# Own chunk scaled with the others, sums of squares on GpSimd, and a reordered last group in a fused Mamba-2 block on eight cores

### What is the reference?

```python
h = x * rsqrt(mean(x * x, -1) + EPS) * norm_w                  # x: (2, 512, 512)
proj = einsum('bsd,od->bso', h, in_proj_w)                     # gate 8192, hBC 8192+2*8*128, dt 128
hBC = silu(causal_conv(hBC, conv_w, conv_b))                   # 4 taps
hid, B, C = ...                                                # 128 heads of 64; 8 groups, state 128
dt = softplus(dt + dt_bias);  A = -exp(A_log)
hid_dt = hid * dt[..., None];  Ac = A * dt                     # chunks of 128 tokens
M = einsum('bcihn,bcjhn->bcijh', Ch, Bh) * exp(segsum(Ac))
Y_diag = einsum('bcijh,bcjhp->bcihp', M, hc)                   # within the chunk
Y_off = ...                                                    # from the earlier chunks
yg = (Y_diag + Y_off + Dp * hid) * silu(gate)
ygr = yg in 8 groups of 1024 channels
ygr = ygr * rsqrt(mean(ygr * ygr, -1) + EPS) * gnorm_w
x = layernorm(x + (x + ygr @ out_proj_w.T))
x = layernorm(x + x @ kernel + bias + lora(x))
```

### What does the change do?

1. The fourth factor in the table that `take_hidden` multiplies with was one and is now dt. The own chunk comes out of VectorE already scaled, and GpSimd's `own_inputs` with its buffer `hc` and its signal `hcs` is gone.
2. The sum over eight tiles of squares was one reduction on VectorE (slot 7), and is now three additions on GpSimd (slot 8). The TensorE product that sums over channels stands behind the first projection of the group after, instead of behind the last one of the same group; the normalising factor follows one tile later.
3. Two high parts of output weights that VectorE made in the last group go to ScalarE, and VectorE's last product of decays with C*B goes to GpSimd. The orders of TensorE, VectorE and ScalarE behind the last projection differ.
4. In groups 1 to 6 ScalarE makes the first high part of the next gate weights before the squares and high parts of y of its tile, not behind them.

```diff
-F_ONE, F_DT, F_CS = PRE, PRE + 1, PRE + 2
+F_DT, F_CS, F_ONE = PRE, PRE + 1, PRE + 2
...
         @block.tensor
             def within(g, h):
                 pe.wait_ge(mm, 2 * g + h + 1)
-                pe.wait_ge(hcs, 2 * g + h + 1)
+                pe.wait_ge(hev, g * CT + (h + 1) * CT // 2)
...
-                                           hc[:, k * HD:(k + 1) * HD], dec[:, k * P:(k + 1) * P],
+                                           hown[:, k * HD:(k + 1) * HD], dec[:, k * P:(k + 1) * P],
...
                     if g > 0 or t > 1:
                         project(1 + g * NT + t)
-                    if t == NT - 1 and g > 0:
-                        sum_channels(g - 1)
+                    if (t == 0 and g > 1) or (t == NT - 1 and g == LAST):
+                        sum_channels(g - 2 if t == 0 else g - 1)
...
-            turn_hidden(LAST, NT - 2)
             project_out(LAST - 1, 2)
             within(LAST, 0)
+            turn_hidden(LAST, NT - 2)
             project_out(LAST - 1, 3)
             turn_hidden(LAST, NT - 1)
             turn_gate(LAST, 0)
...
         @block.scalar
-                    if g == LAST and t == NT - 1:
-                        conv_silu(n - 1)
                     if n > 2:
                         conv_last(n)
...
-                    if t == NT - 1 and g < LAST:
+                    if t == NT - 1:
                         conv_silu(n - 1)
...
+                    if t == NT + GATE_SPLIT[0] and g < LAST:
+                        split_gate((g + 1) * KD)
...
                     if g > 0:
                         own_part(g - 1, t)
...
-                    if g < LAST and t - NT in GATE_SPLIT:
-                        split_gate((g + 1) * KD + GATE_SPLIT.index(t - NT))
...
+                    if t == 7 and g == LAST:
+                        split_out(NG * NPAIR - 1)
+                    if t == 8 and g == LAST:
+                        split_out(g * NPAIR - 1)
                     if t == 8:
                         decay(g, 0)
                         decay(g, 1)
...
         @block.vector
-                if slot == 7:
-                    sum_tiles(g)
...
                     if t == NT - 1 and g == LAST:
-
-                        split_out(g * NPAIR - 1)
                         times_cb(g, 0)
+                        scale_across(g, 0)
                         take_hidden(g, t - 2)
-                        scale_across(g, 0)
-                        times_cb(g, 1)
-                        shift_mean(g - 1)
...
-                    if t == 8 and g == LAST:
-                        split_end()
             take_hidden(LAST, NT - 2)
+            shift_mean(LAST - 1)
             add_within(LAST, 0)
+            take_hidden(LAST, NT - 1)
             add_parts(LAST, 0)
-            take_hidden(LAST, NT - 1)
             apply_gate(LAST, 0)
             add_out(LAST - 1)
+            scale_across(LAST, 1)
             y_lo(LAST, 0)
-            scale_across(LAST, 1)
             add_within(LAST, 1)
...
         @block.gpsimd
+            def sum_squares(g):
+
+                s = sg[:, g % 2, :]
+                pool.wait_ge(sq, 2 * g + 2)
+                G.tensor_tensor(s[:, 0:HALF], s[:, 0:HALF], s[:, HALF:], ALU.add).then_inc(fold4, 1)
+                pool.wait_ge(fold4, g + 1)
+                G.tensor_tensor(s[:, 0:2 * P], s[:, 0:2 * P], s[:, 2 * P:4 * P], ALU.add).then_inc(fold2, 1)
+                pool.wait_ge(fold2, g + 1)
+                need(pool, gones, g)
+                G.tensor_tensor(sqs[:, 0, :], s[:, 0:P], s[:, P:2 * P], ALU.add).then_inc(red, 1)
...
                 if slot == 4:
                     add_parts(g, 1)
+                if slot == 8:
+                    sum_squares(g)
...
-                    if t == 2 and g > 0:
-                        own_inputs(g - 1, 1)
                     if n > 1:
                         tile_lo(n + 3)
-                    if t == 0 and g > 1:
+                    if t == 1 and g > 1:
                         norm_factor(g - 2)
-                    if t == 8:
-                        own_inputs(g, 0)
...
+            pool.wait_ge(dex, 2 * NG)
+            pool.wait_ge(cbd, NG)
+            pool.wait_ge(mm, 2 * NG - 1)
+            G.tensor_tensor(dec[:, HH * P:].rearrange("p (h n) -> p h n", h=HH),
+                            dec[:, HH * P:].rearrange("p (h n) -> p h n", h=HH),
+                            cbm[:, :].unsqueeze(1).to_broadcast([P, HH, P]), ALU.mult).then_inc(mm, 1)
             out_lo(NG * NPAIR - 1)
             norm_factor(LAST - 1)
             out_lo(LAST * NPAIR)
-            own_inputs(LAST, 1)
             out_lo(LAST * NPAIR + 1)
             out_lo(LAST * NPAIR + 2)
```

More of the change, by code:

```diff
@@ L174, in build @@
         ld_last = [sem(f"ld_last{i}") for i in range(2)]
-        end_hi, end_lo, fold, half_sum = (sem(n) for n in "end_hi end_lo fold half_sum".split())
+        end_hi, end_lo, fold, half_sum, fold4, fold2 = (
+            sem(n) for n in "end_hi end_lo fold half_sum fold4 fold2".split())
         wc_hi, wc_lo, wg_hi, wg_lo, wo_hi, wo_lo = (
@@ L184, in build @@
             sem(n) for n in "gate_a gate_b sgd_a sgd_b yoff ydiag".split())
-        hcs, dhs, zos, ys, z2, ygs, sq = (sem(n) for n in "hcs dhs zos ys z2 ygs sq".split())
+        dhs, zos, ys, z2, ygs, sq = (sem(n) for n in "dhs zos ys z2 ygs sq".split())
         red, gones, gsum, rgs, yt, yhi, ylo, outp, accs = (
@@ L224, in y_bank @@
             if g == LAST:
-                return bank[0] if h == 0 else bank[6 - part]
+                return bank[0] if h == 0 else bank[6] if part == 0 else bank[2 + (NG * NTURN - 2) % 2]
             return bank[6 + h]
@@ L484, in turn_gate @@
                 else:
-                    pe.wait_ge(accs, LAST)
+                    pe.wait_ge(hev, NG * CT - 1)
                 for j in y_tiles(g, h, part):
@@ L497, in sum_channels @@
                 if g < LAST:
-                    pe.wait_ge(taps, (g + 1) * NT + NT - 2)
+                    pe.wait_ge(taps, (g + 2) * NT - 2)
                 else:
@@ L679, in split_out @@
             def split_out(q):
-                if q == NG * NPAIR - 2:
+                hi = end_hi if q == NG * NPAIR - 1 else wo_hi
+                if q == NG * NPAIR - 1:
+                    act.wait_ge(ld_last[1], 16)
+                    act.wait_ge(gate_a, NG)
+                elif q == NG * NPAIR - 2:
                     act.wait_ge(ld_last[0], 16)
@@ L686, in split_out @@
                     need(act, outp, q - 1)
-                nc.scalar.copy(out_weights(woh, wch, wgh, q), raw_out(q)).then_inc(wo_hi, 1)
+                nc.scalar.copy(out_weights(woh, wch, wgh, q), raw_out(q)).then_inc(hi, 1)
             def conv_last(n):
@@ L832, in _ @@
                         split_tile(n + 3)
-                    if t == NT - 1 and g < LAST:
+                    if t == NT - 1:
                         conv_silu(n - 1)
-                        if g > 0:
+                        if 0 < g < LAST:
                             split_out((g - 1) * NPAIR + NPAIR - 1)
@@ L860, in _ @@
                         decay(g, 1)
-            act.wait_ge(wo_hi, LAST * NPAIR)
             split_out(LAST * NPAIR)
@@ L901, in take_hidden @@
                 need(dve, yoff, 2 * (g - 1) + h + 1)
-                need(dve, hcs, 2 * (g - 1) + h + 1)
+                need(dve, ydiag, 2 * (g - 1) + h + 1)
                 if g == 0 and t == NT - 2:
@@ L990, in add_out @@
                                        in1=acc[:, :], op0=ALU.mult, op1=ALU.add).then_inc(accs, 1)
[L992 to L1004, removed]
             def own_part(g, slot):
@@ L1198, in out_lo @@
                                 ).then_inc(lo, 1)
[L1200 to L1208, removed]
             def add_parts(g, h):
```

### What did one profiled run look like?

One profiled execution on the slowest core, in us unless ns is written; L12 is line 12 of the kernel. 1 busy time (PEld: TensorE's weight loads), 2 busy tenths in 40 slices (PEclk: granted clock), 3 DMA queues, 4 the chain that ended last, 5 costly groups with the idle time before them and its releaser, 6 DMA issues.

```text
span 470.7 us, 7356 instructions; the slowest of 8 cores (467.6 to 470.7 us)
## 1 busy us (share of the span) xinstructions
PE 444.4 (94%) x2492; PEld 363.4 (77%) x2492; DVE 356.3 (76%) x533; ACT 319.9 (68%) x546; POOL 320.6 (68%) x211
## 2 busy tenths in 40 slices
PE   7988999999999999999999999999999999999694
PEld 5656778887888878886888878887888778888581
DVE  2694699669975798669976898669966898579852
ACT  4557578658965786668965796668766796578410
POOL 5528355766795679776795669577785679566831
PEclk9998999999999999999999999999999999999799
DMA  7926943366456744455436644555336644641100
GB/s 191 320 84 226 280 142 129 113 217 179 127 157 224 173 140 155 157 150 189 134 114 225 180 135 156 202 148 178 122 114 204 175 157 157 222 114 46 46 22 23
DMA packets 33045, 73.26 MB, mean 156 GB/s; under 512 B 3472, under 2 KB 12064, under 8 KB 31600
## 3 DMA queue, kind: packets, MB, share of 16 engines
q1 hardware_dynamic: 32592, 72.18, 50.0%
q10 hardware_dynamic: 288, 0.52, 0.4%
q0 software_dynamic: 128, 0.09, 0.2%
HBM read 72.38 MB, written 0.39 MB: 155 GB/s over the span
## 4 chain that ended last, share of the span: by engine, by line
PE 66%; DVE 18%; issue 5%; ACT 5%; DMA 2%; POOL 2%; SPq 1%; POOLq 0%; DVEq 0%; ACTq 0%
PE bank L367 15%; PE bank L369 15%; PE bank L368 14%; PE bank L453 9%; DVE dec L924 5%; DVE conv L890 4%; PE bank L421 4%; PE bank L467 3%; DVE sqs L965 3%; DMA rawc<-w_tiles 2%; DVE hd L907 2%; DVE ygl L978 2%; PE bank L488 2%; ACT ygh L754 2%; DVE sg L1059 1%
## 5 line engine op out<-in xcount | busy, mean ns | idle before, releaser
L890 DVE SCALAR_TENSOR_TENSOR conv<-bank,ctab,conv 128x511 f32<-128x511 f32 (+3 forms) x240 | 169.9, 708 | 65.6 <-ACT conv L701 59.9
L1183 POOL TENSOR_TENSOR wcl<-rawc,wch 128x512 fp32r<-128x512 f32 x81 | 116.6, 1440 | 65.2 <-ACT wch L670 55.9
L367 PE MATMUL bank<-hTh,wch 128*128 128x512 f32 (+1 forms) x324 | 128.8, 398 | 5.9 <-POOL wcl L1183 3.8
L369 PE MATMUL bank<-hTh,wcl 128*128 128x512 f32 (+1 forms) x324 | 123.8, 382 | 0.0
L368 PE MATMUL bank<-hTl,wch 128*128 128x512 f32 (+1 forms) x324 | 123.2, 380 | 0.0
L701 ACT ACTIVATE conv<-bank,ctab 128x512 f32<-128x512 f32 x80 | 59.5, 744 | 72.4 <-PE bank L369 72.3
L1196 POOL TENSOR_TENSOR wol<-rawo,woh 128x1024 fp32r<-128x1024 f32 x30 | 76.9, 2562 | 24.6 <-ACT woh L687 21.3
L1190 POOL TENSOR_TENSOR wgl<-rawg,wgh 128x1024 fp32r<-128x1024 f32 x32 | 76.8, 2401 | 23.8 <-ACT wgh L677 21.6
L367 PEld LDWEIGHTS bank<-hTh,wch 128*128 128x128 f32 x324 | 61.4, 189 | 23.5 <-POOL wcl L1183 8.4
L369 PEld LDWEIGHTS bank<-hTh,wcl 128*128 128x128 f32 x324 | 61.3, 189 | 12.4
L368 PEld LDWEIGHTS bank<-hTl,wch 128*128 128x128 f32 x324 | 61.5, 190 | 10.2
(11 more groups left out here) (136 smaller groups left out, 650.8 us busy)
## 6 DMA issues: line engine op xcount, KB each, us to landing
rawc<-w_tiles SPq DMA_DIRECT2D x81, 256.0 KB, 3.8
rawg<-w_gate SPq DMA_DIRECT2D x32, 512.0 KB, 4.1
rawo<-w_out SPq DMA_DIRECT2D x30, 512.0 KB, 4.0
dec<-cs_scr SPq DMA_DIRECT2D x8, 1024.0 KB, 7.7
ecsb<-ecs_scr SPq DMA_DIRECT2D x16, 256.0 KB, 5.9
dec<-lora_a SPq DMA_DIRECT2D x1, 1024.0 KB, 11.0
ysv<-lora_b SPq DMA_DIRECT2D x1, 1024.0 KB, 12.1
weff<-ffn_w SPq DMA_DIRECT2D x1, 1024.0 KB, 7.9
```

The source lines that it names most:

```text
L367: nc.tensor.matmul(out_, wh, xh, start=first, stop=False)
L369: return nc.tensor.matmul(out_, wl, xh, start=False, stop=last)
L890: V.scalar_tensor_tensor(out=o, in0=i, scalar=tab(g, w + TAPS - 1 - s), in1=o, op0=ALU.mult, op1=ALU.add).then_inc(done, 1)
L1183: G.tensor_tensor(wcl[:, m % NW].rearrange("p k n -> p (k n)"), rawc[:, m % NRAW, :], wch[:, m % NW].rearrange("p k n -> p (k n)").bitcast ...
```

### How long did it take before?

| What | Value |
|---|---|
| Time, median of 2 runs | 473.88 us (472.12 to 475.64) |
| Profiled execution: its own time, its span | 472.46 us, 470.7 us |
| TensorE matmul busy | 444.4 us (94%) |
| VectorE, ScalarE, GpSimd busy | 356.3, 319.9, 320.6 us (76, 68, 68%) |
| Chain that ended last | TensorE 66%, VectorE 18%, ScalarE 5%, issue 5% |
| TensorE busy from 70 to 420 us, by 50 us windows | 48.53, 49.56, 48.88, 49.29, 48.85, 48.87, 48.87 us |
| TensorE busy from 420 to 445 us and from 445 to 471 us | 20.38 us, 19.24 us (granted clock 0.94 and 0.89 of full) |
| GpSimd, one addition of 128x512, 128x256, 128x128 | 1.29, 0.73, 0.46 us |
| GpSimd, own inputs (`hc<-hd,tmq`) x16 | 1.04 us each |
| GpSimd, low part of 128x1024 output weights | 2.56 us mean |

### What was expected?

TensorE, busy 94% of the span, was taken to bound the kernel, leaving only idle and low-clock time to win: 473 - 5.5 (middle groups) - 5.5 (last group) = 462 us, range 458.5 to 467.5 us.

### Did it help?

The kernel now needs 2.5% less time.

The kernel after takes 461.16 us (median), the kernel before 473.17 us in the same comparison: ratio 0.9745, 95% interval 0.9707 to 0.9783, 12.0 us less. Now and then an execution of any of these kernels is some per cent longer at a lower granted clock on some cores; ratios go by the others. The profiled execution has a span of 458.2 us (470.7 before).

A forecast was written before the change was run, and what follows sets the result against it.

The forecast's parts named there:

- The middle: 5.5 us forecast: Middle groups: 5.5 us won of 8 us of TensorE's waits for the reduction and for low weights, as GpSimd stays loaded.
- The 8 us of waits: Middle groups: TensorE waits 4.2 us for VectorE's reduction and 3.8 us for low weights.
- should be long done: Behind the next group's first projection: GpSimd's three additions, about 2.5 us, should be done before TensorE's sum over channels.
- The tail: 5.5 us forecast: Last group, with VectorE as the path: up to 7 us won less about 1.5 us given back, so 5.5 us.
- The steps named: Last group: TensorE's waits of 2.4 and 2.1 us nearly vanish; 24 products, 5.49 us, run at full clock.
- What the tail gives back: Last group: ScalarE's two casts of 1.03 us, GpSimd's longer weight queue and its taken-over product cost about 1.5 us.
- The strongest way to the other side: Tail: GpSimd's five pieces, 2.4 us stretched to 3.3 us, hold the last output products; tail wins nothing, about 467.5 us.

### Why the time came out as forecast, and which steps did not

**The main cause.** The kernel became 12.0 us faster (473.17 to 461.16 us, ratio 0.9745). The largest part comes from ScalarE making the first high part of the next gate weights ahead of the squares and high parts of y of tile 6. With that order alone in the kernel before it took 467.0 us against 474.65 us (ratio 0.9827, 0.9784 to 0.9869); taken out of the changed kernel it took 468.19 us (ratio 0.9856). Before, GpSimd's low part of the gate came so late that it ran beside VectorE's subtraction in the decays, which took 3.43 us instead of 1.22 us. That pushed both the tile's low weights (2.29 us at that place) and, by way of VectorE, the reduction of squares, so one late instruction was behind two of TensorE's waits in each of the six middle groups: with ScalarE's order alone the 2.7 us of waits for low weights went there, and those for the reduction fell from 4.2 to 1.1 us. By the Trainium skill, "GPSIMD Engine Reference", Key points, GpSimd shares its SBUF interfaces with VectorE, with contention for VectorE instructions that have two SBUF inputs. The trace agrees (3.43 against 1.22 us), and the reduction, with one input, kept its 2.03 us beside GpSimd's 2.40 us.

**What bounds the kernel.** TensorE was named, busy 94%, with idle time and the low clock as all there was to win. Right: no matmul went (2492 before and after), and TensorE is busy 50.00 of 50 us in the middle groups.

**The middle: 5.5 us forecast, 10.0 us measured** between the first and the last projection (417.75 to 407.75 us, medians of the cores). This is the term that was too small, and its working had three faults. The 8 us of waits that it started from held 1.2 us of the first group, which stayed; 6.9 us were there to win. Then only the idle column was counted: 0.45 + 0.70 = 1.15 us of waits a group, while a group became 52.0 - 50.4 = 1.6 us shorter. A product lasts 0.39 us but the next starts 0.23 us behind it, so an estimate from these rows is 0.16 us of lost overlap for each break, which makes 1.5 us; the rest, 0.1 us a group, is not explained. Last, the two waits were taken as two causes, each with a cure of its own, and discounted for GpSimd's load. They had one cause in the main, and both went entirely: 5.8 of the 6.9 us with ScalarE's order alone, the last 1.1 us with the moved sum (with the reduction put back on VectorE they were there again).

**The moved sum: "should be long done" was wrong.** The sum of squares was to be long done on GpSimd when TensorE asks for it, as its three additions were put at 2.5 us from their durations by themselves. In the middle groups they took 4.4 us (270.19 to 274.56 us), as the second and third run beside VectorE's products of decays (1.60 and 1.32 us instead of 0.73 and 0.46), and were done 0.4 us ahead of TensorE. With the sum moved alone the kernel was slower, 476.43 us, ratio 1.0062 (1.0026 to 1.0099), with a wait of TensorE of 1.1 us a group. That GpSimd loses the own inputs (1.03 us just ahead of it) was rightly seen as what pays for it: with them put back into the changed kernel it took 467.56 us and TensorE waited 3.4 us for the sum, while their removal alone brought nothing (ratio 0.9994). What the sum adds on top of the rest is about 2.2 us of the middle (409.95 us with the reduction put back on VectorE, against 407.75 us).

**The tail: 5.5 us forecast, 2.85 us measured** (38.45 to 35.6 us from the last projection to the end). The steps named did come: TensorE's waits of 2.36 and 2.10 us fell to 0.84 and 0.35 us, and the 24 products on the earlier chunks took 2.94 instead of 5.49 us, with the granted clock at 1.00 on all cores where it had been 0.66 to 0.86 between 435 and 445 us. That is 5.8 us won in these rows (3.3 us of waits and 2.5 us of products), against up to 7 us forecast. What the tail gives back was put at 1.5 us and was 2.7 us, so each of the two terms was 1.2 us off, both the same way. The give-back was looked for at ScalarE's casts and in GpSimd's queue; it was at VectorE's two additions of the parts of y, 2.77 and 2.09 us beside GpSimd's subtractions (0.69 us by themselves), and TensorE waited 2.7 us for the low part of y behind them. The first had been stretched before as well (2.02 us), when TensorE was still in its slow products and did not wait for it: so TensorE lost there a part of what it had won by coming earlier. With most of GpSimd's subtractions there left out, the additions took 0.87 and 0.69 us, the wait 0.2 us and the tail 33.2 us. The reordering is worth about 1.5 us of the tail (37.15 us with the old order, in one profiled execution; the times do not resolve it) and the removed own inputs 1.3 us (36.9 us with them).

**The sum.** 462 us was forecast. That the total came so close is in good part luck: the middle was forecast 4.5 us too small and the tail 2.65 us too large. The strongest way to the other side, that GpSimd's queue of low weights holds the last output products and the tail wins nothing, did not come: TensorE never waited for those weights, though GpSimd's work did cost the tail 2.4 us through VectorE.

### What carries over to other kernels?

Where two engines stretch each other's instructions, look in the timeline at what starts together, and move the late one: here one cast made earlier on a third engine (ScalarE) was worth about 8 us by itself, and load shifted between the two was worth nothing or less by itself. Price work that moves to GpSimd by what VectorE does at that place (0.46 us became 1.32 us), and price a wait on an engine whose instructions overlap above its idle time (1.15 us of idle time here went with 1.6 us). Changes that make room for each other (the own inputs and the sum) have to be judged together: alone they were 0 and 3 us slower, together, in the kernel with the old order of ScalarE and the new tail, the middle was 3.4 us shorter than before.

### What did the runs show of the hardware?

- VectorE on two SBUF inputs beside GpSimd: 128x1024 in 3.43 us (1.22 alone), 128x512 in 2.77 and 2.09 us (0.69 alone). GpSimd beside VectorE: 128x128 in 1.32 us (0.46 alone), 128x256 in 1.60 us (0.73 alone).
- Where the rows show when the partner ended, the instruction that starts second takes the rest of the first one and its own time, less 0.1 to 0.2 us (an estimate from the starts and durations): VectorE's subtraction 2.36 + 1.22 = 3.58 us against 3.43 measured, its addition of 128x512 1.55 + 0.69 = 2.24 against 2.09, GpSimd's low part of 128x512 1.13 + 1.27 = 2.40 against 2.29. The one that starts first keeps its time (GpSimd's 2.42 and 2.40 us).
- The stretch repeats to 0.01 us: 3.43 us in the kernel before and in the changed kernel with ScalarE's old order. It is gone (1.21, 1.22 us) where the two no longer start together.
- TensorE's granted clock fell behind a wait of over 2 us (0.66 to 0.86 of full between 435 and 445 us, by core). During the 24 products, which stand behind a second such wait and took 5.49 us, it was 0.51 on the profiled core, the lower of its two levels (1.2 of 2.4 GHz); with waits of 0.84 and 0.35 us it did not fall there.
